# Graph attention with a dense mask: masks moved to GpSimd, and the exponentials made the stationary operand of the aggregation

**Profiler page.** How to read it: one execution, slowest core, us unless ns; L and a number is a source line. 1 busy time by engine, 2 the same in 40 slices (tenths; PEclk the granted TensorE clock), 3 DMA queues, 4 the chain that set the end, 5 groups by cost and what they waited for, 6 DMA issues and landing times.

```text
span 1421.1 us, 34099 instructions
## 1 busy us (share of the span) xinstructions
PE 1381.0 (97%) x12678; PEld 1379.4 (97%) x12678; DVE 1371.2 (96%) x1595; ACT 1344.6 (95%) x1285; POOL 1.0 (0%) x8
## 2 busy tenths in 40 slices
PE   5499999999999999999999999999999999999998
PEld 4499999999999999999999999999999999999998
DVE  6999999999999999999999999999999999999993
ACT  6799999999999999999999999999999999999995
POOL 0000000000000000000000000000000000000000
PEclk9799999999999999999999999999999999999999
DMA  8655555555555555556555565555555565655530
GB/s 178 222 207 198 194 198 212 203 199 203 207 210 195 199 206 209 207 185 225 192 200 193 207 209 199 199 206 207 204 196 200 209 210 186 232 182 208 192 111 6
DMA packets 72081, 277.32 MB, mean 195 GB/s; under 512 B 39280, under 2 KB 39280, under 8 KB 39280
## 3 DMA queue, kind: packets, MB, share of 16 engines
q1 hardware_dynamic: 53616, 272.66, 54.8%
q10 hardware_dynamic: 18432, 4.20, 1.4%
HBM read 274.74 MB, written 2.10 MB: 195 GB/s over the span
## 4 chain that ended last, share of the span: by engine, by line
PE 95%; ACT 2%; DVE 2%; DMA 1%; issue 0%; SPq 0%; ACTq 0%; DVEq 0%
PE sumsT L575 63%; PE turned L566 31%; ACT logits L218 1%; PE sumsT L553 1%; DVE s_cols L359 0%; DMA adj_buf<-in_adj 0%; DMA logits<-in_x 0%; DVE logits L356 0%; ACT mask_buf L210 0%; DVE logits L431 0%; PE sums L583 0%; DVE logits L396 0%; ACT s_rows L232 0%; ACT L251 0%; ACT L236 0%
## 5 line engine op out<-in xcount | busy, mean ns | idle before, releaser
L575 PE MATMUL sumsT<-weights,ent 128*65 128x128 f32 x8192 | 978.2, 273 | 0.0
L575 PEld LDWEIGHTS sumsT<-weights,ent 128*65 128x65 f32 x8192 | 909.5, 138 | 0.0
L431 DVE SCALAR_TENSOR_TENSOR logits<-logits,row_w,relu_buf 128x2048 f32<-128x2048 f32 x256 | 600.5, 2346 | 15.5 <-ACT mask_buf L210 6.7
L396 DVE CUSTOM_DVE_ANT_0 logits<-s_rows,mask_buf 128x2048 f32<-128x2048 f32 x256 | 584.2, 2283 | 0.3 <-ACT s_rows L232 0.3
L251 ACT ACTIVATE weights<-turned 128x1024 f32<-128x1024 f32 x512 | 525.7, 1027 | 47.4 <-PE sumsT L575 47.4
L566 PE MATMUL turned<-ident,logits 128*128 128x128 f32 x4096 | 533.5, 274 | 15.6 <-DVE logits L431 11.9
L244 ACT ACTIVATE relu_buf<-logits,row 128x2048 f32<-128x2048 f32 x256 | 514.6, 2010 | 0.0
L566 PEld LDWEIGHTS turned<-ident,logits 128*128 128x128 f32 x4096 | 462.3, 141 | 16.0 <-issue 16.0
L210 ACT ACTIVATE mask_buf<-adj_buf 128x2048 bf16<-128x2048 int32 x170 | 326.0, 1917 | 2.8 <-DMA adj_buf<-in_adj 2.8
L334 DVE TENSOR_SCALAR mask_buf<-adj_buf 128x2048 bf16<-128x2048 int32 x86 | 104.8, 1218 | 0.0
L259 ACT ACTIVATE h_tile<-x_tile,row 128x64 f32<-128x64 f32 x64 | 27.9, 435 | 0.0
(11 more groups left out here) (49 smaller groups left out, 178.9 us busy)
## 6 DMA issues: line engine op xcount, KB each, us to landing
adj_buf<-in_adj SPq DMA_DIRECT2D x256, 1024.0 KB, 4.7
logits<-in_x SPq DMA_DIRECT2D x4, 512.0 KB, 6.9
ent<-in_L_gnn_entity_embs SPq DMA_DIRECT2D x4, 512.0 KB, 7.6
x_tile<-in_x ACTq DMA_DIRECT2D x64, 32.0 KB, 1.9
out<-out_tile ACTq DMA_DIRECT2D x64, 32.0 KB, 2.8
a_sb<-in_L_gnn_a SPq DMA_DIRECT2D x2, 0.2 KB, 2.3
w_sb<-in_L_gnn_W SPq DMA_DIRECT2D x1, 16.0 KB, 2.1
```

Of the source, the lines that this page charges most:

```text
L396: dve.tensor_tensor_reduce(out=logits[:, slot, cols], in0=s2_rows[:, cols], in1=mask_buf[:, c % 2, :], scale=SLOPE / UNIT, scalar=LOWEST, ...
L431: dve.scalar_tensor_tensor(out=logits[:, slot, cols], in0=logits[:, slot, cols], scalar=row_w[:, slot:slot + 1], in1=relu_buf[:, c % 2, :] ...
L575: last = pe.matmul(sumsT[0:FA, slot, 0:P], ent[:, g, :], weights[:, b % 2, k, :], start=(g == 0), stop=(g == NJ - 1))
```

**Old kernel.**

| what | value |
|---|---|
| median of two runs | 1,422.24 us |
| profiled execution, span | 1,421.1 us |
| PE (TensorE matmul) busy | 1,381.0 us, 97% |
| DVE (VectorE) busy | 1,371.2 us, 96% |
| ACT (ScalarE) busy | 1,344.6 us, 95% |
| POOL (GpSimd) busy | 1.0 us, 0% |
| mean granted TensorE clock | 0.992 of full |
| DMA | 195 GB/s over the span |

**Reference program.**

```python
h = jnp.maximum(_layernorm(x, axis=-1), 0.0)
Wh = h @ W
We = entity_embs @ W
scores = (Wh @ a1)[:, None] + (We @ a2)[None, :]
e = jnp.where(scores > 0, scores, 0.2 * scores)
e = jnp.where(adj > 0, e, -9e15)
attention = jax.nn.softmax(e, axis=1)
h_prime = attention @ entity_embs + h
return x + jax.nn.elu(h_prime)
```

**Change tried.** GpSimd makes the mask of every chunk, by 1 - adj written as unsigned bytes; the masks of ScalarE (1 - adj through a clip at zero, to bfloat16) and of VectorE (adj <= 0, to bfloat16) are gone. In the aggregation the exponentials are the stationary operand and the entities, 65 columns, the moving one, so that the sums stand row by row in PSUM; the copy and the transpose back are gone.

```diff
-        mask_buf = sb("mask_buf", [P, 2, CH], BF16)
+        mask_buf = sb("mask_buf", [P, 2, CH], U8)
...
         @block.gpsimd
...
+            def make_mask(t, c):
+                q = NC // 2 * t + c // 2
+                pool.wait_ge(adj_here[c % 2], 16 * (q + 1))
+                if not known_below(t, 1) or c >= 2:
+                    pool.wait_ge(z_ready, NC * t + c - 1)
+                pool.tensor_scalar(mask_buf[:, c % 2, :], adj_buf[:, c % 2, :], -1.0, 1.0,
+                                   ALU.mult, ALU.add).then_inc(mask_ready[c % 2], 1)
+            for t in range(NT):
+                mask_tile(t, t % RING, t // RING)
...
         @block.scalar
-            def make_mask(t, c):
...
-                nc.scalar.activation(mask_buf[:, c % 2, :], adj_buf[:, c % 2, :], ACT.Relu, bias=1.0,
-                                     scale=-1.0).then_inc(mask_ready[c % 2], 1)
...
         @block.vector
-            def make_mask(t, c):
...
-                dve.tensor_scalar(mask_buf[:, c % 2, :], adj_buf[:, c % 2, :], 0.0, None,
-                                  ALU.is_le).then_inc(mask_ready[c % 2], 1)
...
-            def copy_sums(t, slot):
...
-                dve.tensor_copy(sumsT_sb[:, :], sumsT[0:FA, slot, 0:P]).then_inc(sumsT_copied, 1)
...
-                                         in1=sums[:, 0:FA], op0=ALU.mult, op1=ALU.add).then_inc(y_step, 1)
+                                         in1=acc[:, slot, 0:FA], op0=ALU.mult, op1=ALU.add).then_inc(y_step, 1)
...
             def sum_block(t, slot, b):
...
-                    last = pe.matmul(sumsT[0:FA, slot, 0:P], ent[:, g, :], weights[:, b % 2, k, :],
+                    last = pe.matmul(acc[:, slot, 0:FA], weights[:, b % 2, k, :], ent[:, g, :],
                                      start=(g == 0), stop=(g == NJ - 1))
...
-            def turn_back(t):
...
-                pe.transpose(sums[:, 0:FA], sumsT_sb[:, :], ident[0:FA, 0:FA]).then_inc(sums_turned, 1)
```

More of the change, by code:

```diff
@@ L6, in graph_attention_kernel @@
 def graph_attention_kernel(nc, x, adj, entity, W, a, out):
-    F32, BF16, I32 = mybir.dt.float32, mybir.dt.bfloat16, mybir.dt.int32
+    F32, BF16, I32, U8 = mybir.dt.float32, mybir.dt.bfloat16, mybir.dt.int32, mybir.dt.uint8
     ALU = mybir.AluOpType
@@ L89, in graph_attention_kernel @@
         row_bare = sb("row_bare", [P, RING])
-        sumsT_sb = sb("sumsT_sb", [FA, P])
         inv_den = sb("inv_den", [P, 1])
@@ L103, in graph_attention_kernel @@
         turned = ps("turned", [P, 2, JB, P])
-        sumsT = ps("sumsT", [P, RING, BANK])
+        acc = ps("acc", [P, RING, BANK])
         sums = ps("sums", [P, BANK])
@@ L132, in graph_attention_kernel @@
         block_turned, weights_ready = sem("block_turned"), sem("weights_ready")
-        block_summed, sumsT_copied = sem("block_summed"), sem("sumsT_copied")
-        sums_turned, y_step = sem("sums_turned"), sem("y_step")
+        block_summed, y_step = sem("block_summed"), sem("y_step")
         ent_summed, ent_sum_copied = sem("ent_summed"), sem("ent_sum_copied")
@@ L155, in periods @@
                 body(t, t % RING, t // RING)
-        def mask_by_vector(slot, c):
-            return c == 0 or c == 2 and slot == 0
         def known_below(t, bound):
@@ L200, in _, with mask_tile @@
             pool.memset(ones[:, :], 1.0).then_inc(ones_ready, 1)
+            def make_mask(t, c):
[5 more added lines that the diff above has]
+                                   ALU.mult, ALU.add).then_inc(mask_ready[c % 2], 1)
+            def mask_tile(t, slot, r):
+                for c in range(NC):
+                    make_mask(t, c)
+            for t in range(NT):
+                mask_tile(t, t % RING, t // RING)
         @block.scalar
         def _(act):
-            def make_mask(t, c):
[L206 to L209, removed]
-                nc.scalar.activation(mask_buf[:, c % 2, :], adj_buf[:, c % 2, :], ACT.Relu, bias=1.0,
-                                     scale=-1.0).then_inc(mask_ready[c % 2], 1)
             act.wait_ge(ident_step, 2)
@@ L226, in _ @@
             nc.scalar.activation(ent_sumT[:, :], ent_sumT_ps, ACT.Copy).then_inc(ent_sumT_copied, 1)
-            make_mask(0, 1)
             act.wait_ge(ent_summed, 1)
@@ L231, in _ @@
                 act.wait_ge(s2_done, q + 1)
-                nc.scalar.activation(s2_rows[:, q * BANK:(q + 1) * BANK], sumsT[:, q % RING, :], ACT.Copy,
+                nc.scalar.activation(s2_rows[:, q * BANK:(q + 1) * BANK], acc[:, q % RING, :], ACT.Copy,
                                      scale=UNIT).then_inc(s2_copied, 1)
@@ L299, in period @@
                         store_out(t - 5, older)
[L300 to L305, removed]
                     if c == 2 and in_range(t - 4):
@@ L366, in _ @@
                                       ALU.subtract).then_inc(s2_step, 1)
-            make_mask(0, 0)
             for k in range(PARTS):
@@ L433, in shift_logits, with y_a @@
                                          op0=ALU.subtract, op1=ALU.add).then_inc(shifted, 1)
-            def copy_sums(t, slot):
+            def y_a(t, slot):
                 dve.wait_ge(block_summed, NB * (t + 1))
-                if not known_below(t, 1):
-                    dve.wait_ge(sums_turned, t)
-                dve.tensor_copy(sumsT_sb[:, :], sumsT[0:FA, slot, 0:P]).then_inc(sumsT_copied, 1)
-            def y_a(t, slot):
-                dve.wait_ge(sums_turned, t + 1)
                 if known_below(t, 1):
@@ L483, in period @@
                     if in_range(t):
-                        if c == 3 and in_range(t + 1) and not known_below(t, 1):
-                            make_mask(t + 1, 0)
                         make_z(t, slot, c)
-                        if c == 3 and known_below(t, 1):
-                            make_mask(t + 1, 0)
                         if c == 0 and known_below(t, 1):
@@ L498, in period @@
                         row_b(t - 1, before)
-                    if c == 0 and in_range(t) and mask_by_vector(slot, 2):
-                        make_mask(t, 2)
                     if c == 3 and in_range(t - 3):
@@ L514, in period @@
                         y_c(t - 3, slot)
-                    if c == 3 and in_range(t - 2):
-                        copy_sums(t - 2, older)
                 if in_range(t):
@@ L552, in _ @@
                     for k in range(3):
-                        last = pe.matmul(sumsT[:, q % RING, n * P:(n + 1) * P],
+                        last = pe.matmul(acc[:, q % RING, n * P:(n + 1) * P],
                                          s2_parts[:, k, g:g + 1].to_broadcast([P, P]), ident_bf[:, :],
@@ L571, in sum_block @@
                 if b == 0 and not known_below(t, RING):
-                    pe.wait_ge(sumsT_copied, t - RING + 1)
+                    pe.wait_ge(y_step, Y_STEPS * (t - RING) + 1)
                 for k in range(JB):
                     g = b * JB + k
-                    last = pe.matmul(sumsT[0:FA, slot, 0:P], ent[:, g, :], weights[:, b % 2, k, :],
+                    last = pe.matmul(acc[:, slot, 0:FA], weights[:, b % 2, k, :], ent[:, g, :],
                                      start=(g == 0), stop=(g == NJ - 1))
                 last.then_inc(block_summed, 1)
-            def turn_back(t):
-                pe.wait_ge(sumsT_copied, t + 1)
-                if not known_below(t, 1):
-                    pe.wait_ge(y_step, Y_STEPS * t - 1)
-                pe.transpose(sums[:, 0:FA], sumsT_sb[:, :], ident[0:FA, 0:FA]).then_inc(sums_turned, 1)
             def period(t, slot, r):
@@ L592, in period @@
                         sum_block(t, slot, b)
-                    if b == 4 and in_range(t - 1):
-                        turn_back(t - 1)
             turn_block(0, 0, 0)
             turn_block(0, 0, 1)
-            periods(pe, period, NT + 1)
+            periods(pe, period, NT)
 _INS = ['x', 'adj', 'L0_gnn_entity_embs', 'L0_gnn_W', 'L0_gnn_a']
```

**Predicted.** VectorE, unable to overlap GpSimd's masks, was to bind: 19.0 + 4 x 1.92 = 26.7 us a tile, 64 tiles plus 80 us giving 1,789 us (1,885 with 2.3 us masks); predicted 1,810 us, range 1,400 to 2,030.

**Outcome.** The edit cost 20.2% of the run time.

The changed kernel takes 1,710.43 us (1,710.04 to 1,710.82, two runs) against 1,422.24 us: the ratio is 1.202, 95% interval 1.200 to 1.204, so 20% slower. The profiled execution has a span of 1,709.0 us.

What follows compares the result with a forecast made beforehand.

Steps and rivals of the forecast that it cites:

- That VectorE and GpSimd don't overlap: VectorE's large two-SBUF-input passes and GpSimd's SBUF-reading masks exclude each other, adding four masks to VectorE's tile: at least 26.7 us.
- The price of a mask: Time each GpSimd mask adds to VectorE's tile: at least ScalarE's 1.92 us for the same chunk, four a tile.
- The sum: VectorE's tile, 19.0 + 4 x 1.92 = 26.7 us; 64 tiles and 80 us outside make 1,789 us.
- VectorE's own work: VectorE's tile without GpSimd's masks: about 19.0 us, four passes of 2.28, four of 2.35, plus small ones.
- The time outside the tiles: Part of the run outside the 64 tiles, put at 80 us.
- That the operand order brings TensorE nothing: Swapped aggregation records on TensorE start about 0.11 us apart, as before; about 1,415 us if VectorE and GpSimd overlap.
- The opposite outcome: Engines overlap, records cost half: TensorE 14 us a tile, VectorE's 19.0 binds, 1,300 us; faster by over 2% given 0.18.

**Why the prediction was right, and which terms were off.**

The main cause of the 288 us: a GpSimd mask, which reads SBUF, and a VectorE instruction that has two input tensors in SBUF take turns, and nearly all of VectorE's time in this kernel is spent in such instructions. Each of the four masks a tile holds one VectorE instruction up by about 1.6 us. VectorE, which had been level with TensorE at about 21 us a tile, needs 25.7 us. When VectorE's large passes took their second operand from PSUM, with the same masks beside them, the kernel ran in 1,411 us; when GpSimd wrote the mask buffer without reading, in 1,410 us.

- **That VectorE and GpSimd don't overlap** was the expectation, and it held, though no row of the trace before could show it. With the masks moved alone, the kernel took 1,724.2 us (ratio 1.212), so the loss is theirs and not the operand order's. The Trainium skill (SBUF — State Buffer, "Who interferes with whom") says that a VectorE instruction with two SBUF inputs contends with a GpSimd instruction that reads SBUF and not with one that only writes. The runs agree on both halves: a pass that takes 2.34 us by itself takes 4.00 beside a mask that reads and 2.35 beside a fill that only writes. The same page ("SBUF: two separate sides") says that whichever starts first has the shared ports for its whole instruction. The trace agrees: here a one-column instruction that takes 0.16 us alone took 1.77 us and ended with the mask, at 603.19.
- **The price of a mask was set too high.** The sum took ScalarE's 1.92 us for each, called a bound from below. GpSimd's own mask takes 1.90 us undisturbed, but what VectorE loses by one is less: 1.61, 1.70, 1.50 and 1.63 us in the tile from 601.29 (1.77 - 0.16, 3.98 - 2.28, 3.78 - 2.28, 1.91 - 0.28), 6.44 together, and 6.40 in the tiles behind it. The sum had 4 x 1.92 = 7.68; the difference to 6.40 is 1.28 us a tile, 82 us in all. So 1.92 us was no bound from below. Behind a pass that ended at 610.32 the mask held VectorE's next one until 612.08, which is 1.76 us and not 1.90, and where a small instruction with one tensor in SBUF and one in PSUM (`full_sums`, 65 columns) ran beside the mask the loss was 1.50.
- **VectorE's own work** was put at 19.0 us a tile and is 25.66 - 6.40 = 19.3 (25.66 being the mean of ten tiles, 601.29 to 857.88), 17 us over all tiles in the other direction. The time outside the tiles was put at 80 us and is 1,709.0 - 64 x 25.66 = 67. The predicted 1,810 us also stood 21 us above its own sum of 1,789. The measured 1,710 us lies in the range of 1,400 to 2,030, but so do the 1,411 us of a kernel without the collision. It is the mechanism that was borne out; that the time lies in the range says little.
- **That the operand order brings TensorE nothing** held: 16 records of the aggregation take 1.73 us with 65 moving columns and took 1.75 with 128, and the order changed by itself gave 1,416.2 us, ratio 0.9955. Moving half the columns did not halve anything. The working behind it was weak, though, and there was luck in it. It took four early records with 128 stationary and 64 moving columns, which started about 0.21 us apart, and brought them to 0.11 "at full speed" because they lasted 418 ns against 273 in the loop. That ratio gives 0.14 and not 0.11; 0.11 needs half the clock, and no row shows it there (the granted clock from 4 to 7 us reads 1.00). The 0.11 was borne out by the trace of the changed kernel, not by that working. The Trainium skill (TensorE: Matmul & The Clock Gate, "LDWEIGHTS (loading the stationary operand)") puts a load at its columns over 1.2 in ns, an estimate of 107 ns for 128 columns; the measured spacing of 108 ns agrees. With 65 stationary columns the same estimate is 54 ns, and the spacing was 109, so the load alone does not explain both orders. No run here separated the load from the pass, and what sets the spacing stays open.
- **The opposite outcome**, engines that overlap and records at half their cost, 1,300 us, failed at both of its conditions. Even with the collision removed the kernel stayed at 1,410 us, near the 1,415 forecast for engines that overlap and records that cost the same. TensorE, at about 21 us a tile, was as full as before (busy in all of the 800 us from 500 to 1,300). So taking 326 us from ScalarE could not shorten the run.
- **The granted clock** was not in the sum. It fell from 0.992 to 0.896 of full in the profiled run (0.915 in the other). TensorE, busy throughout before, now waited for VectorE's shifted logits (125 us at its transposes). The low clock came with the collision and not with the operand order: it was 0.95 with the masks alone, 0.990 with the order alone, and 0.994 and 0.995 in the two kernels whose masks or fills did not hold VectorE's large passes up. A stretch of 25.6 us with a mean clock of 0.73 and one with 1.00 held the same VectorE work and the same four masks, so the clock added nothing to the time. With the masks alone the clock was higher, and the time no better.

**What to carry to other kernels.**

Before moving work to an idle GpSimd, count how much of VectorE's time is spent in instructions with two SBUF inputs, and whether GpSimd's would read SBUF: if both hold, price the move as time added to VectorE, not as work done beside it. An idle engine is not always a free one. And where three engines are level, relieving two of them buys nothing while the third stays full: without the collision the kernel still took 1,410 us. Look for such a loss in the mean duration of records against their shortest: VectorE showed 97% busy and no wait to speak of, while a one-column instruction took 1.8 us.

**What the runs showed of the hardware that was not expected.**

- A held VectorE instruction and a held GpSimd instruction both show the hold as busy time. Masks that come first last 1.90 us; those that start while a VectorE pass is at work last 3.84 to 3.93 (601 to 860 us).
- The two engines alternate: the mask that started at 608.24, behind the VectorE pass from 607.98 to 610.32, was done at 612.08, before VectorE's next pass, which had started at 610.25 and ended at 614.23.
- A per-partition scalar in SBUF did not count as a second input: with its second tensor taken from PSUM, the pass that shifts the logits still read the row's bound as a scalar from SBUF, and none of these passes between 500 and 1,300 us took more than 2,350 ns.
- The size of the held instruction does not matter: `row_w`, one element a partition, lost 1.61 us, about as much as passes of 2,048 elements (1.50 to 1.70). `full_sums`, with its second tensor in PSUM, lost nothing beside a mask (0.27 us).
- The write-only fill of 2,048 bytes a partition takes GpSimd 1.81 us, hardly less than the mask of the same size with its conversion and two operations, 1.90 us.
